# A four-layer kernel: a low-rank term and two bias rows folded into weights, work moved from ScalarE to VectorE, new orders

### What does this kernel compute?

```python
# layer 1, N = 64
A = -softplus(A_log)
B_t = x @ WB.T + bB
Delta = softplus(x @ Wd.T + bd)
dA = exp(A * Delta)
dB = (dA - 1.0) / (A + EPS) * B_t
Ct = shifted cumprod(dA)                  # along the sequence
s = cumsum(dB / (Ct + EPS))
Y = (Ct * Ct * s) @ Wo.T + bo
# layer 2
base = x @ W.T + b + (x @ V_r) @ C.T
# layer 3: softmax(Q K.T / 4) V over 1024 keys, transposed, reshaped, @ wo.T
# layer 4, hidden F = 1024, rank 16
def bitlinear(x, w):
    scale = clip(mean(abs(w), axis=1), 1e-5)
    return x @ (clip(round(w / scale), -1, 1) * scale).T
h = bitlinear(x, w_fc) + gate * (x @ v.T @ fast_b.T @ u.T)
r = maximum(h, 0.0)
y = bitlinear(r * r, w_proj)
```

### What does the change do?

- The low-rank term is folded into the `fc` weight: `fc_T` adds v.T·(gate·u·fast_b).T/scale to the ternary weight in PSUM, and the sum, scaled by a bound, is split into two FP16 parts (`w_fc2`). `fc` then takes three products for each half of D and nothing else. The steps `low`, `v_T`, `take`, `v_parts`, `u_parts`, `u_sum`, `h_T`, `h_all` and their buffers go; `u_bound` and `fc_lo` come.
- The rows `bo` and `b_` are loaded as rows and centred on VectorE (`rows`), in place of columns that went through matmuls with `less_mean`.
- The sums of absolute weights (`fc_sums`, `pr_sums`) are one VectorE reduction each in place of ScalarE activations with accumulators.
- The B half of `l0_proj` is evacuated by VectorE, the other half by ScalarE as before.
- The exp and ln of A's softplus (`A_exp`, `A_ln`) stand right after those of Delta.
- All lists of steps have a new order.

```diff
 PE_FIRST = steps("""
-    rank_T.0 ssm_T.0 wo_T.0 l0_proj.0 l0_proj.1 v_T.0 qk_v.0 fc_T.0 lin.0 o_T.0 u_T.0 pr_scales.0 u_fast.0 fc_T.1
-    l0_out.0 l0_out.1 big_T.0 big_all.0 l0_out.2 u_sum.0 l0_out.3 f0_out.0 f0_out.1 f0_out.2 f0_out.3 pr_T.0 h_T.0
-    pr_T.1 h_all.0 G.0 G.1 V.0 V.1
+    rank_T.0 o_T.0 ssm_T.0 lin.0 l0_proj.0 l0_proj.1 qk_v.0 big_T.0 big_all.0 wo_T.0 u_T.0 pr_scales.0 u_fast.0
+    l0_out.0 l0_out.1 pr_T.0 l0_out.2 l0_out.3 u_bound.0 fc_T.0 f0_out.0 f0_out.1 f0_out.2 f0_out.3 pr_T.1 fc_T.1
+    G.0 G.1 V.0 V.1
...
 ACT_FIRST = steps("""
-    softplus_A.0 l0_hi.0 fc_sums.0 l0_hi.1 rank_T.0 l0_hi.2 ssm_T.0 l0_hi.3 w_hi.0 wo_T.0 pr_sums.0 l0_proj.0
...
+    l0_hi.0 l0_hi.1 o_T.0 rank_T.0 ssm_T.0 l0_hi.2 w_hi.0 l0_hi.3 lin.0 l0_proj.0 l0_proj.1 abs.0 exp.0 A_exp.0 ln.0
+    A_ln.0 qk_v.0 ct.0 dA.0 wo_T.0 pr_scales.0 u_T.0 w_hi.1 w_hi.2 u_fast.0 l0_ysq.0 l0_ysq.1 w_hi.3 pr_T.0 f0_xsq.0
...
 DVE_FIRST = steps("""
-    take.0 l0_stat.0 l0_stat.1 l0_stat.2 l0_stat.3 A_coef.0 ssm_norm.0 l0_lo.0 l0_lo.1 fc_scale.0 l0_lo.2 l0_lo.3
...
+    l0_stat.0 o_perm.0 l0_stat.1 l0_stat.2 l0_stat.3 ssm_norm.0 l0_lo.0 l0_lo.1 v_max.0 l0_lo.2 l0_lo.3 w_lo.0
+    pr_sums.0 pr_scale.0 l0_proj.0 fc_sums.0 l0_proj.1 delta.0 A_coef.0 cum.0 fc_scale.0 biggest.0 rden.0 num.0
...
 SP_FIRST = steps("""
-    x.0 w_fc.0 w_wo.0 w_ssm.0 w_lin.0 w_low.0 w_pr.0 w_v.0 l0_T.0 l0_T.1 l0_T.2 l0_T.3 w_o.0 w_qk.0 f0_T.0 f0_T.1
+    x.0 w_o.0 w_ssm.0 w_pr.0 w_lin.0 w_low.0 w_fc.0 w_v.0 l0_T.0 w_wo.0 l0_T.1 l0_T.2 l0_T.3 w_qk.0 f0_T.0 f0_T.1
...
@@ PE
                 if step == "fc_T":
                     bank = prep_bank(s)
+                    pe.wait_ge(prep_ev["u_fast", 0], 1)
                     for f in range(FB):
                         pe.wait_ge(fc_sign, f + 1)
-                        last = pe.transpose(bank[:, f // 4, (f % 4) * P:(f % 4 + 1) * P],
-                                            s_fc[:, f, j * P:(j + 1) * P], ident[:, :])
+                        dst = bank[:, f // 4, (f % 4) * P:(f % 4 + 1) * P]
+                        pe.matmul(dst, s_fc[:, f, j * P:(j + 1) * P], ident[:, :], start=True, stop=False)
+                        last = pe.matmul(dst, n_vl[:, j * P:(j + 1) * P], u_f[:, f * P:(f + 1) * P], start=False,
+                                         stop=True)
+                if step == "u_bound":
+                    bank = prep_bank(s)
+                    pe.wait_ge(prep_ev["u_fast", 0], 1)
+                    for h in range(2):
+                        last = pe.matmul(bank[:, h, :], ones_b[0:r16, :], u_abs[:, h * 512:(h + 1) * 512], start=True,
+                                         stop=True)
-                if step == "low":
-                    T_wait(b, s)
-                    for i in (2 * j, 2 * j + 1):
-                        pe.wait_ge(xT_in["f1", i], b * 16 + 16)
-                    product(T_bank(s)[0:6 * r16, :], [(vT[:, l, k, :], two_pairs(xT_b, r, k, j))
-                                                 for k in range(KD) for l, r in PARTS]).then_inc(T_full, 1)
                 if step == "fc":
                     S_wait(b, s)
                     a, g = fc_of(j)
                     if g == 0:
-                        pe.wait_ge(t_ready, b * 2 + a + 1)
+                        for i in (2 * a, 2 * a + 1):
+                            pe.wait_ge(xT_in["f1", i], b * 16 + 16)
                     for i in range(2):
                         f = slice((2 * g + i) * P, (2 * g + i + 1) * P)
                         last = product(S_bank(s)[:, i, :],
-                                       [(t_fc[:, k, f], two_pairs(xT_b, r, k, a))
-                                        for k in range(KD) for r in (HI, LO)]
-                                       + [(u_parts[:, f], tT[:, half_cols(a)])])
+                                       [(w_fc2[:, l, k, f], two_pairs(xT_b, r, k, a))
+                                        for k in range(KD) for l, r in PARTS])
@@ ACT
-                if step == "softplus_A":
-                    act.wait_ge(w_loaded["wo"], 64)
+                if step == "A_exp":
+                    act.wait_ge(w_loaded["wo"], 48)
                     act.activation(al[:, 1:2], al[:, 0:1], ACT.Abs).then_inc(a_step, 1)
...
-                if step == "fc_sums":
-                    act.wait_ge(w_loaded["fc"], 16)
-                    for f in range(FB):
-                        last = act.activation(t1_fc[:, f, :], n_fc[:, f, :], ACT.Abs, accum_out=fcs[:, 0, f:f + 1])
-                    last.then_inc(fc_sums, 1)
...
                 if step == "l0_proj":
                     act.wait_ge(F_full, b * NF + F_USE[s] + 1)
-                    act.activation(in_time(bt, j), natural(F_bank(s)[0:N, :]), ACT.Identity, bias=b_ssm[0:N, :],
-                                   scale=m_ssm[0:N, 0:1])
                     act.activation(in_time(pre, j), natural(F_bank(s)[N:P, :]), ACT.Identity,
-                                   bias=b_ssm[N:P, :], scale=m_ssm[N:P, 0:1]).then_inc(F_free[F_USE[s] % 2], 1)
+                                   bias=b_ssm[N:P, :], scale=m_ssm[N:P, 0:1]).then_inc(pre_in, 1)
...
-                if step == "low":
-                    act.wait_ge(T_full, b * NT + T_USE[s] + 1)
-                    act.activation(t_part[:, j, :], T_bank(s)[0:6 * r16, :], ACT.Copy).then_inc(t_hi, 1)
@@ DVE
+                if step == "fc_sums":
+                    dve.wait_ge(w_loaded["fc"], 16)
+                    dve.tensor_reduce(fcs[:, 0, :], n_fc, AX_X, ALU.add, apply_absolute_value=True) \
+                       .then_inc(fc_sums, 1)
...
+                if step == "l0_proj":
+                    dve.wait_ge(pre_in, b * 2 + j + 1)
+                    dve.tensor_scalar(in_time(bt, j), natural(F_bank(s)[0:N, :]), m_ssm[0:N, 0:1], b_ssm[0:N, :],
+                                      ALU.mult, ALU.add).then_inc(F_free[F_USE[s] % 2], 1)
...
-                if step == "low":
-                    dve.wait_ge(t_hi, b * 2 + j + 1)
-                    dve.scalar_tensor_tensor(out=t_rest[:, j, :], in0=t_part[:, j, :], scalar=take[:, 0:1],
-                                             in1=T_bank(s)[0:6 * r16, :], op0=ALU.mult, op1=ALU.add) \
-                       .then_inc(T_free[T_USE[s] % 2], 1)
-                    wait_read(dve, b, T_free, NT, T_USE[s])
-                    dve.tensor_copy(t_part[:, j, :], t_rest[:, j, :]).then_inc(t_step, 1)
-                    dve.wait_ge(t_step, b * 2 + j + 1)
-                    dve.scalar_tensor_tensor(out=tT[:, half_cols(j)], in0=t_part[:, j, :], scalar=take[:, 1:2],
-                                             in1=t_rest[:, j, :], op0=ALU.mult, op1=ALU.add).then_inc(t_ready, 1)
```

More of the change, by code:

```diff
@@ L53 @@
+    a_hi.0 f0_ysq.2 a_xsq.1 f0_ysq.3 a_xsq.2 a_hi.1 a_xsq.3 a_hi.2 a_hi.3 w_hi.4 fc_T.1 pr_T.1 G.0 G.1 V.0 V.1
 """)
 ACT_STEPS = steps("""
[L55 to L58, removed]
@@ L69 @@
+    pr_sums.0 pr_scale.0 l0_proj.0 fc_sums.0 l0_proj.1 delta.0 A_coef.0 cum.0 fc_scale.0 biggest.0 rden.0 num.0
+    big_max.0 z.0 u_gate.0 s.0 scales.0 w.0 rows.0 xs.0 pr_sign.0 l0_res.0 l0_res.1 fc_sign.0 f0_lo.0 l0_res.2
+    f0_lo.1 l0_res.3 w_lo.1 u_bound.0 f0_lo.2 f0_lo.3 f0_res.0 fc_lo.0 f0_res.1 a_lo.0 f0_res.2 f0_res.3 a_lo.1
+    h_scale.0 a_lo.2 a_lo.3 w_lo.2 w_lo.3 w_lo.4 fc_lo.1 G.0 G.1 V.0 V.1
 """)
 DVE_STEPS = steps("""
-    l0_stat.0 scores.0 l0_stat.1 l0_stat.2 rinv.0 scores.1 pl.0 l0_lo.0 l0_lo.1 l0_stat.3 scores.2 scores.3 rinv.1
@@ L115 @@
 SP_STEPS = steps("""
-    pT.0 l0_T.0 l0_T.1 l0_T.2 l0_T.3 pT.1 pT.2 pT.3 pT.4 pT.5 pT.6 pT.7 f1_T.0 f1_T.1 f0_T.0 f0_T.1 f1_T.2 f1_T.3
-    f0_T.2 f0_T.3 a_T.0 a_T.1 a_T.2 a_T.3 load.0 store.0 store.1
+    pT.0 l0_T.0 l0_T.1 l0_T.2 l0_T.3 pT.1 pT.2 pT.3 pT.4 pT.5 pT.6 pT.7 f1_T.0 f0_T.0 f1_T.1 f0_T.1 f0_T.2 f1_T.2
+    f1_T.3 f0_T.3 a_T.0 a_T.1 a_T.2 a_T.3 store.0 load.0 store.1
 """)
@@ L198, in sandwich_kernel @@
         w_o = sb("w_o", [P, 2, 2, D], F16)
-        t_fc = sb("t_fc", [P, KD, F], F16)
+        w_fc2 = sb("w_fc2", [P, 2, KD, F], F16)
         sc_fc = sb("sc_fc", [P, FB])
[L202 to L206, removed]
         t_pr = sb("t_pr", [P, FB, D], F16)
@@ L349, in sandwich_kernel @@
         out_done = [sem("out_done0"), sem("out_done1")]
-        w_loaded = {k: sem("w_" + k) for k in ("ssm", "wo", "lin", "qk", "v", "o", "fc", "pr", "low")}
+        w_loaded = {k: sem("w_" + k) for k in ("ssm", "wo", "rows", "lin", "qk", "v", "o", "fc", "pr", "low")}
         ident_zero, ident_ready, ones_ready = sem("ident_zero"), sem("ident_ready"), sem("ones_ready")
@@ L376, in sandwich_kernel @@
         S_USE = {s: n for n, s in enumerate(list(uses("G", "V")) + list(uses("scores", "fc")))}
-        T_USE = uses("pv", "wo", "low", "proj")
+        T_USE = uses("pv", "wo", "proj")
         NF, NS, NT = len(F_USE), len(S_USE), len(T_USE)
@@ L485, in prepare @@
                         sp.dma_start(al[h * N:(h + 1) * N, 0:1], col(A_log)).then_inc(w_loaded["wo"], 16)
```

(152 more changed lines are left out.)

234 lines of the change are left out of this document (87 added, 147 removed).

### Where does the old version spend its time?

One profiled execution on the slowest core, in us unless ns is written; L12 is line 12 of the kernel. 1 busy time (PEld: TensorE's weight loads), 2 busy tenths in 40 slices (PEclk: granted clock), 3 DMA queues, 4 the chain that ended last, 5 costly groups with the idle time before them and its releaser, 6 DMA issues.

```text
span 556.0 us, 8972 instructions
## 1 busy us (share of the span) xinstructions
PE 473.3 (85%) x2974; PEld 308.8 (56%) x2974; DVE 375.5 (68%) x775; ACT 412.5 (74%) x917; POOL 215.6 (39%) x286
## 2 busy tenths in 40 slices
PE   0678666978999899898998999889998999988893
PEld 0245443545685477355764665457753864765372
DVE  4776665766975676868866676869665856664562
ACT  2885684558699994688899956697999846484963
POOL 6560340320244736701336646311537361021237
PEclk9978586989999999999999999999998999999998
DMA  6900126074483125373543252843740224455002
GB/s 195 227 1 1 38 38 152 1 115 87 94 131 72 35 39 152 86 143 75 100 79 68 38 132 77 148 79 75 133 75 19 51 63 110 80 111 100 19 1 75
DMA packets 143393, 46.08 MB, mean 83 GB/s; under 512 B 137584, under 2 KB 140032, under 8 KB 143360
## 3 DMA queue, kind: packets, MB, share of 16 engines
q1 hardware_dynamic: 143360, 45.71, 39.4%
HBM read 7.95 MB, written 4.19 MB: 22 GB/s over the span
## 4 chain that ended last, share of the span: by engine, by line
PE 34%; ACT 29%; DVE 15%; DMA 9%; issue 9%; POOL 3%; SPq 1%; POOLq 0%; ACTq 0%; DVEq 0%
PE ps_S L686 15%; PE ps_T L686 12%; ACT xn_f L918 7%; DMA pT<-ph 4%; PE ps_F L686 3%; DVE nmax L1360 3%; ACT xn_f L930 2%; ACT pr L1031 2%; ACT xn_b L918 2%; ACT r L1041 2%; DVE xn_f L1289 2%; DMA xT_f<-xn_f 2%; DVE ph L1345 2%; ACT pr L1037 2%; DVE st_l L1257 1%
## 5 line engine op out<-in xcount | busy, mean ns | idle before, releaser
L686 PE MATMUL ps_T<-vv,pT 128*128 128x256 f16 x768 | 90.3, 275 | 6.3 <-DMA pT<-ph 5.9
L686 PE MATMUL ps_S<-xT_a,gT 128*128 128x512 f16 x384 | 89.5, 386 | 6.4 <-ACT pr L997 6.4
L686 PEld LDWEIGHTS ps_T<-vv,pT 128*128 128x128 f16 x768 | 74.9, 99 | 21.5 <-DMA pT<-ph 7.6
L686 PE MATMUL ps_S<-xT_b,t_fc 128*128 128x512 f16 x256 | 67.3, 385 | 9.5 <-DVE tT L1356 8.5
L686 PEld LDWEIGHTS ps_S<-xT_a,gT 128*128 128x128 f16 x384 | 37.1, 99 | 53.1 <-ACT pr L997 10.6
L686 PE MATMUL ps_T<-t_pr,r 128*128 128x256 f16 x512 | 57.1, 273 | 2.1 <-DVE r L1380 2.1
L686 PEld LDWEIGHTS ps_T<-t_pr,r 128*128 128x128 f16 x512 | 49.8, 98 | 9.0 <-DVE r L1380 3.0
L1360 DVE TENSOR_REDUCE nmax<-ps_S 128x1 f32<-128x1024 f32 x32 | 38.9, 1215 | 14.4 <-PE ps_S L686 14.4
L997 ACT ACTIVATE pr<-ps_S,nmax,c_qk 128x1024 f32<-128x1024 f32 x32 | 38.4, 1199 | 13.7 <-DVE nmax L1363 13.1
L686 PEld LDWEIGHTS ps_S<-xT_b,t_fc 128*128 128x128 f16 x256 | 24.3, 99 | 41.5 <-DVE tT L1356 8.0
L1380 DVE TENSOR_TENSOR r<-pr,r 128x1024 f16<-128x1024 f32 x24 | 29.3, 1223 | 24.7 <-ACT r L1041 24.6
(11 more groups left out here) (253 smaller groups left out, 1040.1 us busy)
## 6 DMA issues: line engine op xcount, KB each, us to landing
xin<-in_L_attn_x SPq DMA_DIRECT2D x8, 512.0 KB, 4.1
out<-xb SPq DMA_DIRECT2D x16, 256.0 KB, 2.2
r<-in_L_ffn_w_fc SPq DMA_DIRECT2D x1, 1024.0 KB, 9.0
r<-in_L_ffn_w_proj SPq DMA_DIRECT2D x1, 1024.0 KB, 5.9
xT_f<-xn_f SPq DMA_TRANSPOSE x32, 3.2
pT<-ph SPq DMA_TRANSPOSE x32, 4.3
ph<-in_L_ffn_W SPq DMA_DIRECT2D x1, 256.0 KB, 3.5
xb<-in_L_attn_wv SPq DMA_DIRECT2D x1, 256.0 KB, 6.0
```

The source lines that it names most:

```text
L686: last = pe.matmul(dst, lhsT, rhs, start=(n == 0), stop=(n == len(terms) - 1))
```

### What were the times without the change?

| what | value |
|---|---|
| median of 3 runs | 556.65 us (554.69 to 556.83) |
| profiled execution, time | 558.14 us |
| profiled execution, span | 556.0 us |
| PE, PEld busy | 473.3 us, 308.8 us |
| ACT, DVE, POOL busy | 412.5 us, 375.5 us, 215.6 us |
| chain that ended last | PE 34%, ACT 29%, DVE 15%, DMA 9%, issue 9%, POOL 3% |

### Faster or slower?

New time over old: 0.9962, so close to no change.

The changed kernel takes 553.08 us (median of 20 runs, 551.12 to 554.84) and the kernel before 556.11 us (median of 20 runs). The ratio is 0.9962 with a 95% interval of 0.9945 to 0.9979: about 3 us less, a fifth of the 15 us forecast and above the range. The profiled execution took 552.75 us, its span is 550.7 us.

The account below looks back on a forecast made before the run. Three stages set the time, with TensorE the nearest limit in a middle batch (busy 106.96 of 116.38 us). Gains of 8 us in preparation, 4.5 in loop batches and 2.5 in the last sum to 15: 541.5 us, range 533 to 551.

Parts of the forecast that it names:

- the preparation 8: Preparation: 8 us gained from the scattered `bo` load's wait going, weight sums leaving ScalarE and `w_lin` coming earlier.
- the three loop batches 4.5: Loop: 1.5 us gained in each of three batches from the removed round trip and lighter ScalarE and VectorE.
- the last batch 2.5: Last batch: 13.1 us from `low` to the end of `fc` becomes 10.5 us, 2.5 us gained.
- mostly in idle time: Preparation: the added bound product and FP32 accumulations into the folded weight run mostly while TensorE idles; no separate price.
- The two waits named in the preparation: Preparation: ScalarE's first step waits for the 7.03 us `bo` load; TensorE later waits 4.4 us for `w_lin`.
- the round trip of `low`: Each batch: `low`, its ScalarE copy, three VectorE operations, then `fc`; TensorE waited 2.1 us a batch for `tT`.
- The price of four more products a batch: Each batch: the fold's net four extra matmuls at 0.22 us each cost 0.9 us.
- The danger named: VectorE delays row maxima and the scan, four matmuls lengthen batches: 2 us a batch lost, 563 us; slower 0.06.
- bare round trip: Last batch: the 13.1 us from `low` at 519.53 to `fc`'s end at 532.61 shows the round trip alone.

### Why was the prediction wrong?

The sum was 15 us, in three terms: the preparation 8, the three loop batches 4.5, the last batch 2.5; 3 us were measured. In the profiled executions the preparation lost 6.6 us, the three batches gained 9.9 and the last one 2.0. The direction was right, the time was not.

**The preparation is the step that failed, and the low-rank products in it are the main cause of the small gain.** It was said that the work which the fold adds there, a bound and FP32 accumulations into the `fc` weight, would run "mostly in idle time", and it was given no price. The two `fc_T`, the steps that transpose the ternary weight and now add the low-rank term, took 19.7 us of TensorE, and 5.4 us in a kernel that leaves the low-rank products out. These are narrow FP32 products (128 columns, 0.36 us a record at the lower clock, 0.21 at the higher, two records a product), and they stand in TensorE's order ahead of `f0_out`, the product of layer 2, and ahead of G, the first product of attention. The first `f0_out` moved from 68.56 to 75.00 us, the first G from 90.57 to 97.20. With the low-rank term added by two 512-column products in place of eight narrow ones, and nothing else changed, the kernel took 546.97 us and G started at 90.53; with the low-rank products left out it took 543.37 us and G started at 87.94. So they cost 9.3 us of the way to the first G (three runs that have them put it at 97.20, 97.93 and 99.90). Part of this price is clock: behind the narrow products the first 28 records of `f0_out` ran at the lower clock for the most part and took 5.5 us, behind the wide ones 3.5. The mean share of busy time (52.55 of 90.57 us) hid how the idle time lay: 13.0 us of it before TensorE's first product, the rest in waits of 4.5 us at most, and the first `fc_T` needs 11.6 us in a row.

That is not the whole miss of 14.6 us. Even without these products the preparation gained 2.6 us and not 8, so the gain of 8 us was itself too large by 5.4.

The Trainium skill ("TensorE: Matmul & The Clock Gate", section "Weight-path perf modes — Fast Weight Load (FWL) and DoubleRow") says that the fast way of loading weights is not used for FP32; with that the trace agrees: at the lower clock an FP32 load of 128 columns took 310 ns (median of the first `fc_T`) and an FP16 one 151 ns (`f0_out` right behind it). The same page of the Trainium skill ("LDWEIGHTS (loading the stationary operand)") says that the load's time goes by columns and not by rows; the trace agrees here as well, with 308 ns for the 16-row loads of the low-rank products. In turn, a 16-row product took as long as a 128-row one, 0.72 us. That the loads set this time is not shown: with the transposes alone the loads took 333 ns (median) at the lower clock, and the transposes took less time than in turn with the low-rank products.

**The two waits named in the preparation did go, and gave little at the end.** The wait of ScalarE's first steps for the scattered `bo` row went: the first normalisation starts at 7.55 us where it started at 13.27. But the new ScalarE order puts the third and fourth behind `o_T`, whose products follow a transfer that lands at 13.2 us, so the second `l0_proj` starts at 27.39 us, 2 us later than before. With those two steps moved ahead (and one VectorE step moved back) it starts 1.7 us earlier, and the kernel takes 552.1 us, which cannot be told from 553.08; its first G comes 2.0 us before that of another run with the same clock in `u_bound` (97.93 for 99.90). By this one pair the start is worth about 2 us, and two executions with the same first lists lay 2.7 us apart at G, mostly by their clock (97.20 and 99.90). TensorE's 4.4 us wait for `w_lin` went too, but `fc_T` stood in its place, and even with the low-rank products left out the first `f0_out` started at 68.51 us, as before.

**The loop batches gained, for another reason.** Forecast were 1.5 us a batch from the round trip of `low` and from lighter ScalarE and VectorE. Batch by batch 4.2, 1.1 and 4.7 us were measured, the last partly because the kernel before had stretches at the lower clock; between batches at full clock it was 2.0 us (116.38 to 114.34). But with the fold in the old loop orders a batch took 116.19 and 115.93 us, 0.2 to 0.5 us less than before: the 2.2 us wait for `tT` was replaced by waits for the attention output, for the `fc` evacuation and for the last transpose. The price of four more products a batch, 0.9 us forecast, was 0.1 to 0.6 us of TensorE busy time. At full clock the rest comes from the new orders, which the prediction gave no price in the loop. That the three batches gained more than the 4.5 us forecast is therefore no support for the reason given. The orders did not pay without the fold: with `low` put into them, in the one placement that was run, a batch took 126.3 us. The danger named, that VectorE with its added work would lengthen the batches, did not come: in a batch at full clock it was busy 84.19 us, and 86.02 before.

**The last batch came out in size (2.0 us for 2.5), but by a wrong reading.** The 13.1 us from the second `low` to the end of `fc` was taken for a bare round trip. The TensorE timeline of the kernel before shows `fc` products of the first half in it (2.3 us, L686 with `t_fc` and `u_parts`), and a wait of 0.63 us only:

```profile
519.53 1.47 PE L686 MATMUL ps_T<-xT_b,vT 128*96 128x512 f16 x6 [0.58 <-DMA xT_b<-xn_b]
520.84 1.03 PE L686 MATMUL ps_S<-xT_b,t_fc 128*128 128x512 f16 x4
...
523.79 1.02 PE L686 MATMUL ps_S<-xT_b,t_fc 128*128 128x512 f16 x4 [0.63 <-DVE tT L1356]
```

The first half's wait for `tT` was 1.29 us. With the fold in the old order the last batch takes 107.81 us, 0.5 less than before; the new order brings the other 1.5. That the term came out near its size is luck.

Left open: what the B part's move to VectorE and the weight sums' move are worth by themselves, as neither was run alone, and where in the preparation the other 5.4 us of the forecast went.

### What carries over to other kernels?

Folding a small term into a weight moves its price from every use into the preparation: price the preparation's products from rows of their own kind (an FP32 product of 128 columns, by the record), and put them where TensorE is idle, not where it is idle on average. A narrow product that adds into neighbouring slices of one bank can be one wide product. And a wait that is taken out of a loop near its limit may be worth little until the order is made anew (2.2 us of it gave 0.2 to 0.5 here); the order made for it may be much worse without it.

### What did the runs show of the hardware?

FP32 transposes of 128 columns took 0.25 us a record at the lower clock when eight followed one another, and 0.36 us when they alternated with 16-row FP32 products; at the higher clock 0.12 us (sixteen records in 1.95 us) and 0.21 us. Whether the change of rows does this, or the adding into the slice just written, was not tested, and the narrow products were never run by themselves.

TensorE was busy without a gap from 61.2 to 80.5 us, in `u_bound`, the first `fc_T` and the first `f0_out`. It was granted its higher level, 2.4 GHz, until 62 us, then fell to 1.2 GHz while it was busy, and stayed there until 79 (windows of the changed kernel, PEclk after the engines):

```profile
60.00:62.00 2.00, 2.00 (x6) 1.39 (x7) 2.00 (x6) 2.00 (x10) 0.95 (x2) 1.00 0.03 8
62.00:63.00 1.00, 1.00 (x3) 0.18 (x1) 1.00 (x3) 1.00 (x6) 1.00 (x2) 0.84 0.00 0
63.00:79.00 16.00, 16.00 (x53) 10.87 (x53) 7.02 (x17) 6.93 (x24) 2.63 (x4) 0.50 0.34 66
```

So being busy, by the profile, did not keep or bring the higher clock there. The clock rose while the FP16 products of `f0_out` ran, and the four `f0_out` halves behind the narrow products took 5.51 us for 28 records. In the second `fc_T` the clock fell again in the midst of the narrow products (1.00 until 89.5 us, 0.50 from 90). FP32 alone is not the cause: with the low-rank products left out the clock rose within the FP32 transposes (0.50 until 68.0 us, 0.80 to 68.5, where they end). Which activity decides stays open.
